# One transformer layer on one core: the prologue's loads and the SyncE queue in another order

## The chip, the cores and the metric

The kernel runs on one core of a Trainium2 chip. The metric is device time in microseconds of one execution. The core has five engines that run their own instruction streams: TensorE (PE), VectorE (DVE), ScalarE (ACT), GpSimd (POOL) and SyncE (SP). SP, ACT and POOL issue the DMAs.

## The reference

Two batches of 1024 tokens with 256 features, 16 heads of 16, a feed-forward of 1024. A time step gives a scale and a shift for the normalised input; attention has an additive bias (2 x 16 x 1024 x 1024 floats, 134 MB, the bulk of what is read) and a mask. In short:

```python
emb = silu(sin_emb(timestep)) @ W_ada + b_ada
scale, shift = split(emb)
x = ln(src) * (1 + scale) + shift
q, k, v = x @ Wq + bq, x @ Wk + bk, x @ Wv + bv        # 16 heads of 16
scores = q @ k.T / sqrt(16) + attention_bias
probs = softmax(where(src_mask, -inf, scores))
x = x + (probs @ v) @ Wo + bo
h = ln(x) * g2 + beta2
return x + gelu2(h @ W1 + b1) @ W2 + b2
```

## The kernel before

Tokens lie on the 128 partitions in 8 tiles per batch; a group is 4 tiles (512 tokens), so there are four groups k = 0 to 3, two for each batch. Every engine's order of work is written out by hand, and semaphores tie the streams together.

**Prologue.** SP issues the time step, W_ada, x of batch 0, six constants, x of batch 1 and both masks. POOL issues Wq, Wk, Wv, and later six loads for the feed-forward (L313). DVE computes the angle of the time embedding (to L408), ACT its sine and exponential, DVE the silu (L428 to L431), and PE the modulation for both batches (L498, from `w_ada`). DVE takes moments of x (`moments`, L414), aggregates them (L421), and `modulate(k)` turns a group of x into the modulated x1 in place (L444 to L455: a reciprocal, the modulation with its bias, then four tiles times scale, then four tiles plus shift). ACT takes the square root of the variances (`deviation`), then issues the eight bias tiles of head 0.

**Groups.** For each group PE transposes x1 (L509), ACT copies it (`copy_xT`), PE projects q and k in four blocks n = 0 to 3 (L523, two PSUM banks in turn, so block n needs the residue of block n - 2), and then projects v (L241). Each block of q and k is split into three bf16 parts: ACT makes the first (L360), DVE the residue (L480), ACT the second (L349), and DVE (batch 0, L464) or POOL (batch 1, L660) the third. DVE's stream for a group begins, before any residue, with the whole `modulate(k + 1)`. SP stores the parts to DRAM (L299, three stores a block) behind `store_x1`, which stores x1 plus the output bias, an add that POOL makes (L654) in a single buffer: add k waits until store k - 1 has landed. At k = 2 SP also loads the stacked q and k of heads 0 and 1 (`load_stacks`). ACT turns the masks into floats between its other work, six tiles beside each group (`convert_mask`, L342).

**Heads.** For each of 32 heads and each of 8 query tiles: PE makes scores (L770), DVE subtracts and takes the minimum (L679) from the bias tile in `ring`, to which POOL has added the mask (L640, seven tiles of eight; PE adds the other), ACT exponentiates (L721), PE transposes the probabilities (L781), ACT and DVE copy these to SBUF (L742, L697), PE multiplies with v (L794). `ring` holds eight tiles, one head: SP reloads a tile (L203) when PE has transposed it. Head 1's bias is loaded by SP's second block, after all part stores have landed, and PE waits for the same before head 1. After the heads comes the feed-forward.

Of the kernel before, what the change touches and what calls it, by code (L numbers as in the profile page):

```python
# [28 lines left out]
B, S, D, H, F = 2, 1024, 256, 16, 1024  # L29
HD = D // H  # L30
U = B * H
T = S // P
DC = D // P
FC = F // P
GT = 4
GN = GT * P
NG = S // GN
MASKS_BESIDE = -(-B * S // P // (B * NG - 1))
QK = 2 * DC
# [35 lines left out]
def layer_kernel(nc, a, out):  # L75
# [8 lines left out]
    with ctx:  # L84
# [112 lines left out]

        shifted = sem("shifted")
        stacks_in = [sem(f"stacks_in{i}") for i in range(2)]

# [59 lines left out]
        @block.sync  # L260
        def _(sp):
            for dst, src in early_loads:

                sp.dma_start(dst, src, allow_slow_non_contiguous=True).then_inc(early_in, 16)
            sp.dma_start(w_ada, as_chunks("W_ada")).then_inc(w_ada_in, 16)
            for b in range(B):
                sp.dma_start(x1[:, b, :, :], a["x"][b, :, :].rearrange("(t p) d -> p t d", p=P))\
                  .then_inc(x_in_ready[b], 16)
                for dst, src in (const_loads if b == 0 else []):
                    sp.dma_start(dst, src, allow_slow_non_contiguous=True).then_inc(consts_in, 16)  # L270
            for b in range(B):
                sp.dma_start(mask_u8[b], a["mask"][b, :, :].rearrange("(t p) k -> p t k", p=P))\
                  .then_inc(mask_in[b], 16)

            def store_x1(k):
                b, g = divmod(k, NG)
                sp.wait_ge(x1_b_o_ready, k + 1)
                sp.dma_start(x1_dram[b, g * GN:(g + 1) * GN, :].rearrange("(c p) d -> p c d", p=P),
                             x1_b_o[:, :, :]).then_inc(x1_saved, 16)

            store_x1(0)
            for k in range(B * NG):
                b, g = divmod(k, NG)
                if k + 1 < B * NG:
                    store_x1(k + 1)
                if k == NG:

                    for s in range(2):
                        for n in range(QK):
                            sp.wait_ge(parts_saved[s][n], stored_parts(NG // 2))  # L290
                    load_stacks(sp, 0, 0)
                    load_stacks(sp, 1, 1)
                for n in range(QK):

                    sp.wait_ge(part3_ready[b], QK * g + n + 1)
                    dst = (q_parts, k_parts)[n // DC]
                    first_head = b * H + (n % DC) * (H // DC)
                    for part in range(PARTS):
                        sp.dma_start(dst[first_head:first_head + H // DC, part, :, g * GN:(g + 1) * GN],  # L299
                                     qk_parts[k % 2][:, n, part, :]).then_inc(parts_saved[k % 2][n], 16)  # L300

        @block.gpsimd
        def _(pool):
            for w, name in ((w_q, "Wq"), (w_k, "Wk"), (w_v, "Wv")):
                pool.dma_start(w, as_chunks(name)).then_inc(w_in, 16)

            pool.memset(v_st[:, :, :, :], 0.0).then_inc(pool_step, 1)
            pool.wait_ge(pool_step, 1)
            pool.memset(v_st[:, :, :, HD:HD + 1], 1.0)
            pool.wait_ge(consts_in, 16 * len(const_loads))  # L310
            pool.tensor_copy(ident_bf[:, :], ident[:, :]).then_inc(fixed_ready, 1)
            for dst, src in ffn_loads:
                pool.dma_start(dst, src, allow_slow_non_contiguous=True).then_inc(ffn_w_in, 16)  # L313

        @block.scalar
        def _(act):
# [9 lines left out]
            deviation(0)  # L326
            for t in range(T):
                load_bias(act, 0, t)
            act.wait_ge(w_in, 16 * 3)
# [21 lines left out]

            copy_xT(0)
            act.wait_ge(b_qs_ready, 1)
            for k in range(B * NG):
# [14 lines left out]
                second_part(k, QK - 1)  # L369
                convert_mask(MASKS_BESIDE * k + QK, MASKS_BESIDE * (k + 1))  # L370
                if k == B * NG - 2:

                    act.activation(e_neg, e_neg, ACT.Exp)

        @block.vector
        def _(dve):
# [33 lines left out]

            def moments(b):
                dve.wait_ge(x_in_ready[b], 16)
                for t in range(T):
                    last = nc.vector.bn_stats(stats[:, b, t, :], x1[:, b, t, :])  # L414
                return last

            def variance(b):

                step(moments(b))
                for t in range(T):  # L420
                    last = nc.vector.bn_aggr(mean_var[:, b, t, :], stats[:, b, t, :])  # L421
                step(last)
                nc.vector.tensor_scalar(mean_var[:, b, :, 1], mean_var[:, b, :, 1], EPS, None, ALU.add)\
                  .then_inc(var_ready, 1)

            dve.wait_ge(en_ready, 1)

# [3 lines left out]
            nc.vector.tensor_copy(silu_wide, silu.rearrange("p (c o) -> p c o", o=1)  # L431
                                  .broadcast_to([P, DC * B, P])).then_inc(silu_ready, 1)
            dve.wait_ge(consts_in, 16 * len(const_loads))
            nc.vector.tensor_scalar(b_qs, b_q, HD ** -0.5, None, ALU.mult).then_inc(b_qs_ready, 1)
            variance(0)

            def modulate(k):

# [14 lines left out]
                step(last)  # L453
                for t in tiles:
                    last = nc.vector.scalar_tensor_tensor(  # L455
# [10 lines left out]

            modulate(0)
            for k in range(B * NG):
                b, g = divmod(k, NG)
                if g == 0 and b + 1 < B:  # L470
                    variance(b + 1)
                if k + 1 < B * NG:
                    modulate(k + 1)
                for n in range(QK):
# [8 lines left out]
                    if b == 0 and n > 0:  # L483
                        third_part(k, n - 1)
                if k + 1 < B * NG:
                    save_v(dve, k)
# [49 lines left out]
        probs_ready = sem("probs_ready")  # L536
        pt_ready = [sem(f"pt_ready{i}") for i in range(2)]
        act_saved, dve_saved = sem("act_saved"), sem("dve_saved")
# [5 lines left out]
        pts = [big[:, i, :, :] for i in range(2)]  # L544
        HALF = T // 2

# [70 lines left out]
        def _(sp):  # L617
            def head(u, parity, ahead=True):
                for t in range(T):

                    sp.wait_ge(pt_ready[1], T + T * u - T + t + 1)
                    load_bias(sp, u, t)
                    if t == 5 and ahead:

                        sp.wait_ge(scores_ready, T * u)
                        load_stacks(sp, u + 1, 1 - parity)

            for s in range(2):
                for n in range(QK):
                    sp.wait_ge(parts_saved[s][n], stored_parts(NG * B // 2))  # L630
            head(1, 1)
            head_pairs(sp, 2, U - 2, head)
# [124 lines left out]
        def _(pe):  # L757
# [68 lines left out]

            for s in range(2):
                for n in range(QK):
                    pe.wait_ge(parts_saved[s][n], stored_parts(NG * B // 2))
            head(1, 1, 0, before=1)  # L830
# [436 lines left out]
```

## Time and profile before

| | |
|---|---|
| median of three runs | 720.01 us (719.32 to 720.2) |
| the profiled execution's own time | 719.79 us |
| its span, first to last instruction | 718.0 us |
| mean granted TensorE clock | 0.983 |
| busy share of the span | PE 94%, ACT 80%, POOL 78%, DVE 76% |
| granted clock in 40 slices of 18 us, in tenths | 9799989999999999999999999999999999999999 |
| bytes moved | 172.58 MB, mean 240 GB/s |

Busy time of PE counts matmuls whose ends are modelled. The clock is the share of full speed that was granted: 0.5 is the lower level, 1.2 GHz, and 1 the higher, 2.4 GHz; a slice is a mean over both. The heads run from about 85 to 597 us of the span, the groups ahead of them, the feed-forward behind them.

### The profile page before, as it was taken

Reading aid. Unit: us, or ns where it says so; the run is one execution under the profiler, and the core shown is the slowest. Engines: PE = TensorE matmul, PEld = TensorE weight load, DVE = VectorE, ACT = ScalarE, POOL = GpSimd, SP = SyncE. Lnnn points to the kernel's source line nnn. Section 1 sums busy time; section 2 is a strip of 40 time slices with the busy share of each in tenths; the row PEclk is TensorE's granted clock in tenths of the full one; section 3 lists DMA queues with packets and bytes.
Section 4 is the critical chain, followed back from the end, with each engine's and each line's share of the span. In section 5 each row is a group of like instructions: output and inputs, shape, how many; then the busy total and the mean of one; then the engine's idle time right before and its main releaser. Section 6 shows DMA issues by size and latency. Waiting matters only on the chain.

```text
span 718.0 us, 17425 instructions
## 1 busy us (share of the span) xinstructions
PE 675.7 (94%) x5640; PEld 473.9 (66%) x5640; DVE 546.5 (76%) x1005; ACT 577.0 (80%) x824; POOL 558.2 (78%) x290
## 2 busy tenths in 40 slices
PE   3678879999999999999999999999999998899997
PEld 1336546666666666666666666666666666789897
DVE  4775678888888888888888888888888886576331
ACT  2368678989999899899989989999899996877550
POOL 3124969999999989998989899998999955183490
PEclk9799989999999999999999999999999999999999
DMA  8956589998999999899999999999999870000001
GB/s 273 367 194 207 171 268 317 301 305 289 294 294 286 315 314 298 288 290 301 286 314 315 292 300 295 298 278 303 304 316 300 284 230 7 0 1 30 31 1 59
DMA packets 68445, 172.58 MB, mean 240 GB/s; under 512 B 9409, under 2 KB 26305, under 8 KB 68417
## 3 DMA queue, kind: packets, MB, share of 16 engines
q1 hardware_dynamic: 66304, 164.86, 71.1%
q10 hardware_dynamic: 1152, 4.19, 1.5%
q0 software_dynamic: 960, 3.15, 1.2%
q8 instruction: 17, 0.28, 0.2%
q14 instruction: 12, 0.09, 0.0%
HBM read 161.69 MB, written 10.49 MB: 240 GB/s over the span
## 4 chain that ended last, share of the span: by engine, by line
PE 56%; POOL 24%; issue 7%; DVE 6%; ACT 3%; DMA 2%; DVEq 0%; SPq 0%; POOLq 0%; ACTq 0%
POOL ring L640 23%; PE banks L781 18%; PE banks L770 9%; PE banks L794 9%; PE banks L1196 6%; PE banks L1182 5%; DVE big L697 2%; PE banks L523 2%; PE banks L767 1%; DMA ring<-in_bias 1%; PE banks L1159 1%; DVE ring L679 1%; PE banks L241 1%; PE banks L498 1%; PE banks L580 1%
## 5 line engine op out<-in xcount | busy, mean ns | idle before, releaser
L640 POOL TENSOR_TENSOR ring<-ring,neg_mask 128x1024 f32<-128x1024 f32 x224 | 472.5, 2145 | 39.1 <-DMA ring<-in_bias 39.0
L679 DVE CUSTOM_DVE_ANT_0 ring<-banks,ring 128x1024 f32<-128x1024 f32 x256 | 312.1, 1220 | 72.8 <-issue 59.6
L721 ACT ACTIVATE ring<-ring,neg_max 128x1024 f32<-128x1024 f32 x256 | 294.8, 1152 | 37.8 <-DVE neg_max L679 30.5
L781 PEld LDWEIGHTS banks<-ident,ring 128*128 128x128 f32 x2048 | 237.5, 141 | 66.5 <-DVE big L697 15.2
L781 PE MATMUL banks<-ident,ring 128*128 128x128 f32 x2048 | 269.4, 275 | 4.4 <-DVE big L697 1.7
L742 ACT ACTIVATE big<-banks 128x512 f32<-128x512 f32 x320 | 181.9, 589 | 14.8 <-PE banks L781 14.8
L770 PE MATMUL banks<-k_st,q_st 128*128 128x512 bf16 x512 | 154.1, 383 | 3.9 <-DVE neg_max L679 2.0
L794 PE MATMUL banks<-big,v_st 128*32 128x256 f32 x2048 | 136.4, 385 | 0.0
L697 DVE COPY big<-banks 128x512 f32<-128x512 f32 x192 | 130.9, 682 | 2.6 <-PE banks L781 2.6
L794 PEld LDWEIGHTS banks<-big,v_st 128*32 128x32 f32 x2048 | 53.7, 109 | 43.5 <-issue 21.0
L770 PEld LDWEIGHTS banks<-k_st,q_st 128*128 128x128 bf16 x512 | 42.5, 98 | 52.1 <-DVE neg_max L679 36.2
L931 POOL TENSOR_TENSOR gated_lo<-unsplit,gated_hi 128x512 fp32r<-128x512 f32 x32 | 41.1, 1297 | 42.6 <-ACT gated_hi L1001 41.4
L523 PE MATMUL banks<-big 128*128 128x512 f32 x64 | 33.7, 680 | 7.8 <-DVE big L480 7.0
L654 POOL TENSOR_TENSOR x_b_o<-ctx_all,b_o_row 128x1024 f32<-128x1024 f32 x4 | 9.4, 2352 | 37.0 <-DVE ctx_all L455 20.1
L1099 DVE SCALAR_TENSOR_TENSOR unsplit<-banks,cols,sig 128x512 f32<-128x512 f32 x32 | 23.7, 750 | 16.3 <-ACT sig L996 16.1
L996 ACT ACTIVATE sig<-banks,cols 128x512 f32<-128x512 f32 x32 | 21.9, 689 | 13.3 <-PE banks L1182 13.1
L523 PEld LDWEIGHTS banks<-big 128*128 128x128 f32 x64 | 13.4, 218 | 25.9 <-issue 15.2
L1110 DVE TENSOR_TENSOR v_all<-banks,v_all 128x512 f32<-128x512 f32 x8 | 5.5, 689 | 26.1 <-PE banks L1196 21.3
L1001 ACT ACTIVATE gated_hi<-unsplit 128x512 fp32r<-128x512 f32 x32 | 20.0, 625 | 3.3 <-DVE unsplit L1099 3.3
L1182 PE MATMUL banks<-hT_hi,w_hi 128*128 128x512 f32 x64 | 20.0, 393 | 1.6 <-DVE unsplit L1099 1.6
L679 DVE DVE_READ_ACCUMULATOR2_ANT neg_max<- 128x1 f32 x256 | 21.1, 82 | 0.0
L1182 PE MATMUL banks<-hT_lo,w_hi 128*128 128x512 f32 x64 | 19.7, 390 | 0.0
(126 smaller groups left out, 541.7 us busy)
## 6 DMA issues: line engine op xcount, KB each, us to landing
ring<-in_bias SPq DMA_DIRECT2D x248, 512.0 KB, 4.9
q_st<-q_parts SPq DMA_DIRECT2D x64, 96.0 KB, 4.3
ring<-in_bias ACTq DMA_DIRECT2D x8, 512.0 KB, 16.3
k_st<-k_parts SPq DMA_DIRECT2D x64, 64.0 KB, 4.1
k_st<-k_parts SPq DMA_DIRECT2D x32, 96.0 KB, 4.2
ctx_all<-in_x SPq DMA_DIRECT2D x2, 1024.0 KB, 9.3
big<-in_mask SPq DMA_DIRECT2D x2, 1024.0 KB, 20.3
w<-in_W POOLq DMA_DIRECT2D x2, 1024.0 KB, 13.6
```

Source lines behind the costliest of these rows:

```text
L523: last = nc.tensor.matmul(banks[:, 2 + n % 2, :], w[:, kc, c * P:(c + 1) * P], xT[k % 2][:, kc, :], start=(kc == 0), stop=(kc == DC - 1))
L640: pool.tensor_tensor(ring[:, t, :], ring[:, t, :], neg_mask[:, bass.ds(u // H, 1), t, :].rearrange("p o k -> p (o k)"), ALU.add).then_inc( ...
L679: nc.vector.tensor_tensor_reduce(out=ring[:, t, :], in0=banks[:, s:s + 2, :].rearrange("p b n -> p (b n)"), in1=ring[:, t, :], scale=-1.0, ...
L697: nc.vector.tensor_copy(pts[parity][:, HALF:T, t * P:(t + 1) * P], banks[:, pt_bank(1, t), :].rearrange("p (k q) -> p k q", k=HALF))\
L721: act.activation(ring[:, t, :], ring[:, t, :], ACT.Exp, scale=-1.0, bias=neg_max[:, parity, t:t + 1]).then_inc(probs_ready, 1)
L742: act.activation(pts[parity][:, half * HALF:(half + 1) * HALF, t * P:(t + 1) * P], banks[:, pt_bank(half, t), :].rearrange("p (k q) -> p k ...
L770: last = nc.tensor.matmul(banks[:, s + c, :], q_st[:, parity, t * P:(t + 1) * P], k_st[:, parity, c * 512:(c + 1) * 512], start=t not in P ...
L781: last = nc.tensor.transpose(banks[:, pt_bank(half, t), k * P:(k + 1) * P], ring[:, t, kt * P:(kt + 1) * P], ident[:, :])
L794: last = nc.tensor.matmul(banks[VW * j:VW * (j + 1), 6, 0:QW], v_st[:, parity, kt, :], pts[parity][:, kt, j * QW:(j + 1) * QW], start=(kt ...
L931: pool.tensor_tensor(gated_lo[g][:, f, :], unsplit[:, f % STAGED, :], gated_hi[g][:, f, :].bitcast(F32), ALU.subtract)\
L1182: last = nc.tensor.matmul(banks[:, f % UP_BANKS, :], (w_1_hi, w_1_lo)[left][:, kc, f * P:(f + 1) * P], (hT_hi, hT_lo)[right][b][:, DC * g ...
L1196: last = nc.tensor.matmul(banks[:, UP_BANKS + i, j * D:(j + 1) * D], (gated_hi[g], gated_lo[g])[left][:, f, t * P:(t + 1) * P], (w_2_hi, w ...
```

## The change

Loads: SP issues x of batch 0 ahead of W_ada, then the constants, x of batch 1 and the mask of batch 0; the mask of batch 1 goes behind the first `store_x1`. POOL issues Wq, Wk and Wv only when x of batch 0 has landed, and the six feed-forward loads only when two groups of x1 are complete. ACT issues four bias tiles of head 0 after the first copies of xT and the other four at the end of group 0.

DVE: the moments of four tiles of batch 0 come before the wait for ACT's exponential, the rest after the silu. `modulate` is cut into `scale_x1` and `shift_x1`; for groups 2 and 3 they follow the residues of blocks 0 and 1 of the group before.

SP: `load_stacks` of head 1 moves from k = 2 to k = 3. Bias tiles 0 to 3 of head 1 are loaded between the last part stores (k = 3), and its other four in the second block, ahead of the wait for the parts. PE waits before head 1 for the parts of one buffer alone.

```diff
-            sp.dma_start(w_ada, as_chunks("W_ada")).then_inc(w_ada_in, 16)
-            for b in range(B):
+            def load_x(b):
                 sp.dma_start(x1[:, b, :, :], ...).then_inc(x_in_ready[b], 16)
-                for dst, src in (const_loads if b == 0 else []):
-                    sp.dma_start(dst, src, allow_slow_non_contiguous=True).then_inc(consts_in, 16)
-            for b in range(B):
+            def load_mask(b):
                 sp.dma_start(mask_u8[b], ...).then_inc(mask_in[b], 16)
+            load_x(0)
+            sp.dma_start(w_ada, as_chunks("W_ada")).then_inc(w_ada_in, 16)
+            for dst, src in const_loads:
+                sp.dma_start(dst, src, allow_slow_non_contiguous=True).then_inc(consts_in, 16)
+            load_x(1)
+            load_mask(0)
...
             store_x1(0)
+            load_mask(1)
             for k in range(B * NG):
...
                     load_stacks(sp, 0, 0)
+                if k == NG + 1:
                     load_stacks(sp, 1, 1)
                 for n in range(QK):
+                    if k == B * NG - 1:
+                        sp.wait_ge(pt_ready[1], T + n + 1)
+                        load_bias(sp, 1, n)
                     sp.wait_ge(part3_ready[b], QK * g + n + 1)
...
         def _(pool):
+            pool.wait_ge(x_in_ready[0], 16)
             for w, name in ((w_q, "Wq"), (w_k, "Wk"), (w_v, "Wv")):
...
+            pool.wait_ge(x1_ready, NG)
             for dst, src in ffn_loads:
...
             deviation(0)
-            for t in range(T):
-                load_bias(act, 0, t)
             act.wait_ge(w_in, 16 * 3)
...
             copy_xT(0)
+            for t in range(HALF):
+                load_bias(act, 0, t)
             act.wait_ge(b_qs_ready, 1)
...
                 convert_mask(MASKS_BESIDE * k + QK, MASKS_BESIDE * (k + 1))
+                for t in range(HALF, T if k == 0 else HALF):
+                    load_bias(act, 0, t)
...
-            def moments(b):
+            def moments(b, tiles):
...
+            moments(0, range(GT))
             dve.wait_ge(en_ready, 1)
...
+            variance(0, GT)
             dve.wait_ge(consts_in, 16 * len(const_loads))
             nc.vector.tensor_scalar(b_qs, b_q, HD ** -0.5, None, ALU.mult).then_inc(b_qs_ready, 1)
-            variance(0)
...
-            modulate(0)
+            scale_x1(0)
+            shift_x1(0)
             for k in range(B * NG):
...
-                if k + 1 < B * NG:
-                    modulate(k + 1)
+                if k == 0:
+                    scale_x1(1)
+                    shift_x1(1)
                 for n in range(QK):
...
                     if b == 0 and n > 0:
                         third_part(k, n - 1)
+                    if n < 2 and 0 < k < B * NG - 1:
+                        (scale_x1, shift_x1)[n](k + 1)
...
-            def head(u, parity, ahead=True):
-                for t in range(T):
+            def head(u, parity, ahead=True, first=0):
+                for t in range(first, T):
...
+            head(1, 1, first=QK)
             for s in range(2):
                 for n in range(QK):
                     sp.wait_ge(parts_saved[s][n], stored_parts(NG * B // 2))
-            head(1, 1)
...
             head(0, 0, 0, before=0)
-            for s in range(2):
-                for n in range(QK):
-                    pe.wait_ge(parts_saved[s][n], stored_parts(NG * B // 2))
+            for n in range(QK):
+                pe.wait_ge(parts_saved[0][n], stored_parts(NG * B // 2))
```

## Rows read from the trace of the kernel before

**Rows 1.** Windows, two heads: us, busy by engine (instructions), clock, DMA share, GB/s.

```profile
400.00:431.60 31.60, 31.50 (x301) 21.18 (x296) 27.13 (x49) 28.74 (x42) 28.98 (x15) 1.00 0.92 299
```

**Rows 2.** Timeline, 0 to 36 us: start, length, engine, line, what, count, idle before.

```profile
2.15 0.48 SPq L267 DMA_DIRECT2D ctx_all<-in_x  x1
...
9.45 0.17 DVE L428 TENSOR_SCALAR big<-big 128x4 f32<-128x4 f32 x1 [1.79 <-ACT big L320]
...
10.55 5.65 PE L498 MATMUL banks<-big 128*128 128x512 f32 x8 [10.55 <-DVE big L431]
...
14.11 2.70 DVE L414 BATCH_NORM_STATS2 big<-ctx_all 128x6 f32<-128x256 f32 x8
...
17.73 3.77 ACTq L203 DMA_DIRECT2D ring<-in_bias  x8
...
18.20 0.69 DVE L447 TENSOR_TENSOR big<-banks,big 128x512 f32<-128x512 f32 x1
18.21 0.72 POOL L313 DMA_DIRECT2D cols<-in_beta  x1
...
20.96 1.67 DVE L455 SCALAR_TENSOR_TENSOR ctx_all<-ctx_all,big 128x256 f32<-128x256 f32 x4
...
22.74 1.94 PE L509 MATMUL banks<-ident,ctx_all 128*128 128x128 f32 x8 [6.54 <-issue]
...
25.45 10.25 PE L523 MATMUL banks<-big 128*128 128x512 f32 x16 [0.78 <-ACT big L335]
...
30.03 0.75 DVE L480 SCALAR_TENSOR_TENSOR big<-banks,big 128x512 f32<-128x512 f32 x1 [0.61 <-ACT big L360]
```

**Rows 3.** Timeline, groups 1 and 2, 39 to 68 us.

```profile
39.87 3.60 PE L523 MATMUL banks<-big 128*128 128x512 f32 x8
...
41.79 0.69 ACT L360 ACTIVATE odd_parts<-banks,big 128x512 bf16<-128x512 f32 x1
41.94 2.35 POOL L654 TENSOR_TENSOR x_b_o<-ctx_all,b_o_row 128x1024 f32<-128x1024 f32 x1 [16.87 <-DMA x_dram<-x_b_o]
42.24 2.20 DVE L448 TENSOR_SCALAR big<-big 128x256 f32<-128x256 f32 x1
...
48.57 5.40 PE L523 MATMUL banks<-big 128*128 128x512 f32 x8 [5.10 <-DVE big L480]
...
58.13 3.60 PE L523 MATMUL banks<-big 128*128 128x512 f32 x8
...
63.63 3.70 PE L523 MATMUL banks<-big 128*128 128x512 f32 x8 [1.90 <-DVE big L480]
```

**Rows 4.** Timeline, group 3 to head 2, by engine.

```profile
63.00 2.36 POOL L654 TENSOR_TENSOR x_b_o<-ctx_all,b_o_row 128x1024 f32<-128x1024 f32 x1 [12.71 <-DVE ctx_all L455]
...
71.50 7.14 PE L523 MATMUL banks<-big 128*128 128x512 f32 x16
...
85.50 1.04 PE L781 MATMUL banks<-ident,ring 128*128 128x128 f32 x8
...
93.31 2.77 SPq L203 DMA_DIRECT2D ring<-in_bias  x6
...
96.72 12.59 POOL L640 TENSOR_TENSOR ring<-ring,neg_mask 128x1024 f32<-128x1024 f32 x6 [7.80 <-DMA ring<-in_bias]
...
97.27 1.14 PE L781 MATMUL banks<-ident,ring 128*128 128x128 f32 x8 [0.43 <-ACT ring L721]
...
103.09 1.94 PE L781 MATMUL banks<-ident,ring 128*128 128x128 f32 x8 [1.67 <-DVE big L697]
...
120.37 1.09 PE L781 MATMUL banks<-ident,ring 128*128 128x128 f32 x8
```

**Rows 5.** DMA issues, 0 to 110 us: KB each, median us from issue to landing.

```profile
ctx_all<-in_x SPq DMA_DIRECT2D x2, 1024.0 KB, 9.3
...
big<-in_W_ada SPq DMA_DIRECT2D x1, 512.0 KB, 4.6
```

**Rows 6.** The masks' loads (line L272): issue to landing.

```profile
DMA to landing us min/median/max: 13.5/20.3/27.0
```

More of the change, by code:

```diff
@@ L34 @@
 FC = F // P
+HALF = T // 2
 GT = 4
@@ L198, in layer_kernel @@
         shifted = sem("shifted")
+        pt_ready = [sem(f"pt_ready{i}") for i in range(2)]
         stacks_in = [sem(f"stacks_in{i}") for i in range(2)]
@@ L409, in _, with variance @@
               .then_inc(angle_ready, 1)
-            def moments(b):
+            def moments(b, tiles):
                 dve.wait_ge(x_in_ready[b], 16)
-                for t in range(T):
+                for t in tiles:
                     last = nc.vector.bn_stats(stats[:, b, t, :], x1[:, b, t, :])
                 return last
-            def variance(b):
-                step(moments(b))
+            def variance(b, first=0):
+                step(moments(b, range(first, T)))
                 for t in range(T):
@@ L432, in _, with scale_x1 @@
                                   .broadcast_to([P, DC * B, P])).then_inc(silu_ready, 1)
+            variance(0, GT)
             dve.wait_ge(consts_in, 16 * len(const_loads))
             nc.vector.tensor_scalar(b_qs, b_q, HD ** -0.5, None, ALU.mult).then_inc(b_qs_ready, 1)
-            variance(0)
-            def modulate(k):
+            def scale_x1(k):
                 b, g = divmod(k, NG)
@@ L453, in modulate, with shift_x1 @@
                 step(last)
-                for t in tiles:
+            def shift_x1(k):
+                b, g = divmod(k, NG)
+                for t in range(g * GT, (g + 1) * GT):
                     last = nc.vector.scalar_tensor_tensor(
@@ L536, in layer_kernel @@
         probs_ready = sem("probs_ready")
-        pt_ready = [sem(f"pt_ready{i}") for i in range(2)]
         act_saved, dve_saved = sem("act_saved"), sem("dve_saved")
@@ L544, in layer_kernel @@
         pts = [big[:, i, :, :] for i in range(2)]
-        HALF = T // 2
         ctxT_ready = sem("ctxT_ready")
@@ L617, in _ @@
         def _(sp):
-            def head(u, parity, ahead=True):
-                for t in range(T):
+            def head(u, parity, ahead=True, first=0):
+                for t in range(first, T):
                     sp.wait_ge(pt_ready[1], T + T * u - T + t + 1)
```

## The prediction

> **What bounds the kernel now.** I read the windows first. In the middle of the run a stretch of 31.60 us holds the matmuls of two heads (2 x 148 by the code, 301 there), and PE is busy for 31.50 of it at clock 1.00 [rows 1]. So a head costs PE 15.8 us and nothing else can shorten it: masks on POOL, the bias stream and DVE follow PE there. The change touches nothing in a head. What it can move is the moment from which PE runs without a gap. The timeline shows that moment: up to it PE has pieces of work with gaps, 6.54 us before the first transposes [rows 2], 5.10 and 1.90 us in the splits of q and k [rows 3], 1.67 us and more before head 1 [rows 4]; from head 2 (first transposes at 120.37) on it is back to back. So I follow one time from checkpoint to checkpoint: first transposes of x (22.74), start of group 1 (39.87), of group 2 (58.13), x1 complete (63.00, where POOL's add is released), head 1 (103.09), head 2 (120.37). What head 2 gains, the end gains. In the first 16 matmuls of L523 PE also ran at the lower of its two clocks (1.2 of 2.4 GHz) for most of the time: 10.25 us, against 7.14 us for the same 16 at 71.50 [rows 2, 4]; the page's line of granted clocks has its lowest slice there, 0.7 from 18 to 36 us.
>
> **Step 1, x first.** Before, DVE took the moments of x only after the activation of the time embedding (14.11), and L447, the first step that needs the modulation matmuls, began at 18.20 [rows 2]. Now four of the eight tiles come in DVE's wait for ACT before L428, 1.79 us long. Eight take 2.70, four 1.35, so x must have landed by 8.05 to cost nothing. Its DMA takes the place of W_ada's, some 0.47 us ahead of its own 2.15 [rows 2], so it is issued at 1.68. W_ada's half as many bytes landed in 4.6 us in company of Wq, Wk and Wv; x took 9.3 behind them all [rows 5]. Those three now wait for x. I take 5.5 us (near W_ada's row, as x is alone), landing at 7.2. Ends: 4.6 gives nothing more, 9.3 lands at 11.0 and makes all that follows 2.9 us late. W_ada lands behind it, before the matmuls at 10.55, and Wq to Wv, issued from 7.2 on, have until the projections.
> The other four moments, eight aggregates, root and reciprocal then take DVE from 10.5 to some 13.2 (1.35, 0.7, 0.2, 0.2, with gaps; the aggregates and roots are estimates from the space between 16.81 and 18.20 in [rows 2]). The modulation's matmuls, 8 in 5.65 us from 10.55, give batch 0 after four: 13.4 by their mean, 14.0 as I take it, since PE comes out of a pause and the early ones are the slow ones; 16.2 is the outer end. So L447 goes from 18.20 to 14.0, and the first transposes from 22.74 to 18.5: **4.2 us earlier** (2.0 to 4.8).
>
> **Step 2, group 0.** Unchanged, DVE still does variance(1) and modulates group 1 (twice 1.67 in four STT, as L455, and 2.70 for moments, with aggregates 6.8 us) ahead of the first residue. It did so from 22.6 to 29.4, and L480 came at 30.03, waiting for ACT. Now DVE is free at 25.3. PE pauses 2.2 us instead of 6.54 ahead of the transposes; the pause of 1.90 before 63.63 was followed by 3.70 us for 8 matmuls (full rate), the one of 5.10 before 48.57 by 5.40 (half at first) [rows 3]. I take full rate; then the first two projections are ready when DVE is, the first residue ends at 26.05, two more projections (3.60 for 8, the row at 39.87) and 4.2 for transposes and v (35.70 to 39.87) follow: group 1 begins at 33.9 instead of 39.87, **6.0 us earlier**. At half rate the shift remains 4.2, which is the lower end. Four bias loads issued by ACT between the copies of xT and the first part cost 1.9 us (8 in 3.77 [rows 2]) and are covered by the first projections.
>
> **Step 3, group 1.** Before, DVE modulated group 2 ahead of the splits and PE stood for 5.10 us [rows 3]. Now the first residue goes ahead, scale_x1(2) follows, then the second residue, a third part and shift_x1(2). But the other four bias loads are issued by ACT just before its first part of group 1, and nothing covers them: ACT was back to back there (41.79, 1.92 behind the start of the group), so the part comes at 33.9+1.9+1.9 = 37.7. Part 0.69, residue 0.75: 39.2. Reciprocal 0.2, L447 0.69, L448 0.3 (estimate, half of L447's 512 columns), four STT 1.67: 42.1. Residue 0.75, third part 0.7, shift 1.67: 45.3. Transposes and v 4.2: group 2 at 49.6 instead of 58.13, **8.5 us earlier** (2.5 more).
> L448 took 2.20 us in this place, and it ended with POOL's add (41.94 for 2.35) [rows 3]. That add will stand elsewhere: POOL now issues the six late weight loads (0.72 each [rows 2]) only when group 1's x1 is ready (25.3), and ahead of all its adds. So add 0 runs at 30 to 32, the store behind it, and add 1 waits for that store to land, 37 to 38 by a landing of some 5 us, ending about 40, where L448 begins at 40.1. I take no cost; the ends are 0 and 1.9.
> The Trainium skill's page "SBUF — State Buffer", section "Who interferes with whom", calls the port pair that VectorE and GpSimd share an exclusive lock: the one that comes second stands until the first is done. By that rule the loss would return in whole if add 1 started just ahead of L448, and the sum would be 707.2 instead of 705.3. The trace agrees: 2.20 us, ending 0.15 behind the add.
>
> **Step 4, group 2 and x1.** Group 3's modulation goes between the splits as well. Projection 1.9, part 0.69, residue 0.75, scale 1.67, residue 0.75, shift 1.67: x1 complete 7.6 us after the group's start, 57.2, where it was 4.9 after it (63.00). So **2.7 of the 8.5 are given back** on POOL's path: 5.8 earlier. PE in return does not stand 1.90 us.
>
> **Step 5, head 0 and head 1.** POOL, released at 63.00, worked without a gap to 88.92 (96.72 less its idle 7.80) through its add, eight third parts and seven masks: 25.9 us. Then it waited 7.80 us for head 1's bias, issued at 93.31 behind all part stores, usable 3.4 us later. Now four tiles are issued as head 0's transposes free the ring, from about 1.5 us after they begin, each followed by three part stores (about 2.2 us by the spacing that SP had, an estimate); tile 0 lands before POOL is done, the others come faster than its 2.1 us a mask. So POOL goes on: 57.2+25.9+4.2 (two masks, 12.59 for six)+2.1 (from two masks, 100.92, to 103.09) = 89.4 for head 1's transposes. PE's side: group 3 starts 12.2 after group 2 (7.6 and 4.3, and the pause left), 61.8; 14.0 to head 0's first transposes (71.50 to 85.50), 75.8; 12.9 to the end of the last (97.27+1.14), and up to 0.9 to the next, 89.6 [rows 4]. Both limits meet; I take 89.8, with 0.2 for residues that now wait for POOL's third parts. Head 1 is **13.3 us earlier**.
> Head 1 to head 2 took 17.3 instead of 15.8 us, as PE came out of its pause at half rate (1.94 us for eight transposes that took 1.04 at 85.50). Without the pause **1.5 more**: 14.8, call it 14.7 as the 0.1 is within my reading.
>
> **Sum.** 4.2 + 1.8 + 2.5 - 2.7 + 7.5 + 1.4 = 14.7. The profiled execution took 719.79 (span 718.0 and 1.8 around it): 705.1. The median shown is 0.2 above it: 705.3.
>
> **Rivals.**
> (a) Low clock and the port. PE falls to half rate in the 2.2 us pause (1.67 us ahead of head 1 was followed by half rate, so a short pause proves nothing) and L448 meets POOL: 1.8 + 1.9 lost, 709.0. For it: both were seen here. Against: head 1's start is partly set by POOL, and the pause at 63.63 did no harm.
> (b) Head 1's bias doesn't come early. SP works in order: if a part store in k = 3 waits for a third part, or load_stacks(1), now ahead of these, is late, the loads slip to where they were. Then only the 5.8 us of x1 stay: 714.0. Against: SP needs 4 x 2.2 us in a time in which POOL needs 13.
> (c) The slower side: the mask of batch 1. Its load moves behind store_x1(0), which waits for POOL's late add; it is issued at 32.7 instead of 11. ACT needs it in group 1 for its ninth conversion, at 43.7 by the steps above. So it decides from 11.0 us of landing on. The two masks took 13.5 and 27.0 [rows 6]. At 13.5 ACT stands 2.5 us, 707.8; at 27.0 it stands 16.0, and with 14.7 gained the result is 721.3, slower than before. For it: bias tiles and late weights, over 4 MB, move into the same time. Against: the 27.0 were behind the bias and a whole queue; by then the queue of SP holds only the store. I estimate 8 to 9 us.
> (d) The loop takes it back: POOL or the bias stream trails PE in the steady heads. A stall of 0.5 us in each of 30 heads would make it 720. Against: PE has 0.1 us idle in 31.60 [rows 1], and the phase of bias to PE is set anew in each head by PE's own transposes.
>
> **How the numbers follow.** Forecast 0.58, and its own range is 701 to 709 (x late 2.9, port 1.9 above; modulation matmuls by their mean and shorter ACT issues below). (a) 0.24, (b) 0.10, (c) 0.05 on its slower side, (d) 0.03. A measurement of this kernel tells about 0.2% from no change. Faster: 0.58+0.24+0.10 = 0.92; same 0.03 (d); slower 0.05 (c). The range reaches to (b): 700.5 to 714, and leaves out (c), (d) and the tails.
>
> **What would show it.** Step 1: L447 at 14, first L509 at 18.5. Step 2: group 1 near 34, the granted clock near 1 around 20 us. Step 3: no 5 us pause of PE before 48, L448 at 0.3 us or at 2; ACT's first part of group 1 behind four issues. Step 4: POOL's fourth add 7.6 us behind group 2's start. Step 5: POOL without idle between its last third part and head 1's first mask, and PE without half rate in head 1. The prediction is wrong if ACT waits for in_mask, if head 1's first mask waits for DMA, or if PE's idle share in the heads is above 0.3%.

## The result and the profile after

The changed kernel takes 713.46 us (median of 4 runs, 712.87 to 714.68) against 719.71 of the kernel before on the same chip: ratio 0.9915 [0.9898, 0.9932]. The forecast was 705.3. It is faster, by 0.85% where 2% was forecast.

| | before | after |
|---|---|---|
| the profiled execution's own time, us | 719.79 | 712.87 |
| its span, us | 718.0 | 711.1 |
| mean granted TensorE clock | 0.983 | 0.997 |
| busy share: PE, ACT, POOL, DVE | 94, 80, 78, 76% | 94, 81, 79, 77% |

Lines have moved: L536 is the transposes of x1 (before L509), L550 the projections (L523), L806 the transposes of the probabilities (L781), L466 and L467 the first steps of the modulation (L447, L448), L478 its shift, L487 the third part on DVE, L665 the mask on POOL (L640), L679 its add (L654), L205 the bias load (L203). The first view is the timeline of PE in the kernel after, with POOL's fourth add, which starts when x1 is complete: start, length, engine, line, what, count, idle before and what ended it. It answers to [rows 2 to 4].

```profile
18.75 1.06 PE L536 MATMUL banks<-ident,ctx_all 128*128 128x128 f32 x8 [2.68 <-issue]
...
34.02 3.60 PE L550 MATMUL banks<-big 128*128 128x512 f32 x8
...
50.08 3.67 PE L550 MATMUL banks<-big 128*128 128x512 f32 x8
...
58.22 2.36 POOL L679 TENSOR_TENSOR x_b_o<-ctx_all,b_o_row 128x1024 f32<-128x1024 f32 x1 [8.10 <-DVE ctx_all L478]
...
77.49 1.04 PE L806 MATMUL banks<-ident,ring 128*128 128x128 f32 x8
...
92.19 1.06 PE L806 MATMUL banks<-ident,ring 128*128 128x128 f32 x8 [1.36 <-DVE big L722]
...
113.39 1.09 PE L806 MATMUL banks<-ident,ring 128*128 128x128 f32 x8 [0.94 <-DVE big L722]
```

| checkpoint, us | before | predicted | after |
|---|---|---|---|
| first transposes of x1 | 22.74 | 18.5 | 18.75 |
| group 1 | 39.87 | 33.9 | 34.02 |
| group 2 | 58.13 | 49.6 | 50.08 |
| x1 complete (POOL's fourth add) | 63.00 | 57.2 | 58.22 |
| head 0, first transposes | 85.50 | 75.8 | 77.49 |
| head 1 | 103.09 | 89.8 | 92.19 |
| head 2 | 120.37 | 105.7 | 113.39 |

Read the last two columns downwards. Up to x1 the forecast holds to 1.0 us; it is 2.4 us off at head 1 and 7.7 at head 2. Behind head 2 nothing differs: 718.0 - 120.37 = 597.6 before, 711.1 - 113.39 = 597.7 after. So the missing 7.7 us lie ahead of head 2, and 5.3 of them between head 1 and head 2, which took 21.2 us instead of 15.9.

The second view is the windows of the kernel after: stretch, us, busy time (instructions) of PE, its weight loads, DVE, ACT and POOL, clock, DMA share, GB/s. The last row answers to [rows 1].

```profile
79.00:91.00 12.00, 11.20 (x72) 6.97 (x70) 10.76 (x20) 11.84 (x17) 9.43 (x6) 1.00 0.78 257
91.00:103.00 12.00, 8.39 (x73) 5.00 (x74) 5.95 (x11) 6.34 (x9) 8.46 (x4) 1.00 1.00 315
...
400.00:431.60 31.60, 31.50 (x298) 21.16 (x297) 27.14 (x49) 28.75 (x41) 30.47 (x16) 1.00 0.93 300
```

In the middle of the run PE is still busy for 31.50 of 31.60 us. From 91 to 103, in head 1, PE and POOL are idle for 30% of the time, DVE and ACT for half of it, and the DMA engines alone are full (share 1.00). The third view, timelines of SP and then POOL in that place, tells why.

```profile
65.41 1.29 SPq L212 DMA_DIRECT2D q_st<-q_parts  x3
...
76.38 1.51 SPq L212 DMA_DIRECT2D q_st<-q_parts  x3
77.93 1.83 SPq L212 DMA_DIRECT2D k_st<-k_parts  x4
79.80 0.42 SPq L205 DMA_DIRECT2D ring<-in_bias  x1
80.27 2.34 SPq L313 DMA_DIRECT2D q_parts<-odd_parts  x3
82.66 0.51 SPq L205 DMA_DIRECT2D ring<-in_bias  x1
83.21 1.91 SPq L313 DMA_DIRECT2D q_parts<-odd_parts  x3
85.16 0.69 SPq L205 DMA_DIRECT2D ring<-in_bias  x1
...
88.12 0.50 SPq L205 DMA_DIRECT2D ring<-in_bias  x1
...
90.90 1.01 SPq L205 DMA_DIRECT2D ring<-in_bias  x2
```

```profile
84.46 2.14 POOL L665 TENSOR_TENSOR ring<-ring,neg_mask 128x1024 f32<-128x1024 f32 x1 [0.31 <-DMA ring<-in_bias]
87.90 2.14 POOL L665 TENSOR_TENSOR ring<-ring,neg_mask 128x1024 f32<-128x1024 f32 x1 [1.30 <-DMA ring<-in_bias]
91.83 2.14 POOL L665 TENSOR_TENSOR ring<-ring,neg_mask 128x1024 f32<-128x1024 f32 x1 [1.79 <-DMA ring<-in_bias]
95.17 2.13 POOL L665 TENSOR_TENSOR ring<-ring,neg_mask 128x1024 f32<-128x1024 f32 x1 [1.20 <-DMA ring<-in_bias]
98.81 4.22 POOL L665 TENSOR_TENSOR ring<-ring,neg_mask 128x1024 f32<-128x1024 f32 x2 [1.51 <-DMA ring<-in_bias]
104.99 29.43 POOL L665 TENSOR_TENSOR ring<-ring,neg_mask 128x1024 f32<-128x1024 f32 x14 [1.96 <-DMA ring<-in_bias]
```

POOL, which [rows 4] show waiting once for 7.80 us, now waits for bias ahead of every mask of head 1 except inside the pair at 98.81. Since each of the first five masks starts when its tile has landed, its start less the start of its load is the time of that load: 4.7, 5.2, 6.7, 7.1 and 7.9 us (84.46 - 79.80, and so on). From the first to the fifth mask 14.35 us pass, where POOL needs four times 2.14. Of these, 11.10 are the spacing of the loads (79.80 to 90.90) and 3.25 the growth of the landing time. So 2.5 us are lost to spacing and 3.25 to landing.

### The profile page after: what moved, and what is told of

The parts are those of the page before. It is cut to its first block, busy times and chain, and to the rows that moved or that the text cites. A ratio compares the mean times of both kernels' runs of the same rounds, so it can differ in the third digit from the quotient of the medians.

```text
span 711.1 us, 17423 instructions
## 1 busy us (share of the span) xinstructions
PE 670.8 (94%) x5640; PEld 469.3 (66%) x5640; DVE 548.8 (77%) x1005; ACT 576.9 (81%) x824; POOL 558.6 (79%) x290
## 4 chain that ended last, share of the span: by engine, by line
POOL 43%; PE 36%; issue 8%; DVE 5%; DMA 4%; ACT 3%; SPq 1%; POOLq 0%; DVEq 0%; ACTq 0%
POOL ring L665 41%; PE banks L806 10%; PE banks L1220 6%; PE banks L1206 5%; PE banks L795 5%; PE banks L819 5%; DMA big<-in_mask 2%; PE banks L1183 1%; DVE big L722 1%; DMA ring<-in_bias 1%; PE banks L792 1%; DMA x_dram<-x_b_o 1%; POOL x_b_o L679 1%; DVE ring L704 1%; POOL big L685 1%
## 5 line engine op out<-in xcount | busy, mean ns | idle before, releaser
L665 POOL TENSOR_TENSOR ring<-ring,neg_mask 128x1024 f32<-128x1024 f32 x224 | 472.5, 2145 | 36.4 <-DMA ring<-in_bias 36.4
L806 PEld LDWEIGHTS banks<-ident,ring 128*128 128x128 f32 x2048 | 235.8, 140 | 70.1 <-DVE big L722 16.1
L806 PE MATMUL banks<-ident,ring 128*128 128x128 f32 x2048 | 268.8, 274 | 6.7 <-ACT ring L746 2.6
L550 PE MATMUL banks<-big 128*128 128x512 f32 x64 | 29.7, 604 | 5.7 <-DVE big L505 4.8
L550 PEld LDWEIGHTS banks<-big 128*128 128x128 f32 x64 | 11.4, 190 | 21.7 <-issue 11.0
L679 POOL TENSOR_TENSOR x_b_o<-ctx_all,b_o_row 128x1024 f32<-128x1024 f32 x4 | 9.4, 2358 | 20.8 <-DMA x_dram<-x_b_o 12.6
L704 DVE DVE_READ_ACCUMULATOR2_ANT neg_max<- 128x1 f32 x256 | 21.2, 83 | 0.0
L356 ACT ACTIVATE neg_mask<-big 128x1024 bf16<-128x1024 uint8 x16 | 16.6, 1051 | 4.1 <-DMA big<-in_mask 4.1
```

What stands on the lines that cost most here:

```text
L550: last = nc.tensor.matmul(banks[:, 2 + n % 2, :], w[:, kc, c * P:(c + 1) * P], xT[k % 2][:, kc, :], start=(kc == 0), stop=(kc == DC - 1))
L665: pool.tensor_tensor(ring[:, t, :], ring[:, t, :], neg_mask[:, bass.ds(u // H, 1), t, :].rearrange("p o k -> p (o k)"), ALU.add).then_inc( ...
L704: nc.vector.tensor_tensor_reduce(out=ring[:, t, :], in0=banks[:, s:s + 2, :].rearrange("p b n -> p (b n)"), in1=ring[:, t, :], scale=-1.0, ...
L806: last = nc.tensor.transpose(banks[:, pt_bank(half, t), k * P:(k + 1) * P], ring[:, t, kt * P:(kt + 1) * P], ident[:, :])
```

## The experiments

Two theories for the part that is missing. **Queue:** the three part stores between two loads take SP's time, so loads come too far apart. **Bytes:** the stores' transfers take DMA engines' time from the bias that follows. Rival: **prologue**, that what was left undone ahead of head 0 (port, mask) is the larger part. "Head 2" below is the start of its first transposes, as in the table.

**Stores behind head 1's bias.** The last group's part stores leave the loop and follow the loads of heads 2 to 5, one block behind each.

```diff
                 for n in range(QK):
...
-                    sp.wait_ge(part3_ready[b], QK * g + n + 1)
-                    ...
+                    if k < B * NG - 1:
+                        store_parts(sp, k, n)      # the same wait and three stores
...
             head(1, 1, first=QK)
+            for n in range(QK):
+                head(2 + n, n % 2)
+                store_parts(sp, B * NG - 1, n)
             for s in range(2):
...
-            head_pairs(sp, 2, U - 2, head)
+            head_pairs(sp, 2 + QK, U - 2, head)
```

> The changed kernel, with the twelve part stores of k = 3 taken out from between head 1's bias loads: three each go behind the bias loads of heads 2 to 5. Theory A (stores and bias loads share SP's stream, by issue time or by bytes): POOL's first six masks of head 1 follow one another without waiting, head 1's first transposes at about 91.3 us, head 2's at 107 to 108 instead of 113.4; time 707 us. Theory B (the bias stream alone, with the stacks, fills the DMA engines when heads 0 and 1 reload the ring, stores or not): head 1 to head 2 still takes about 20 us; time 712 or more.

Measured: 707.58 us, 0.9819 [0.9791, 0.9847]. Timeline of SP, POOL and PE, then the window:

```profile
78.97 8.04 SPq L205 DMA_DIRECT2D ring<-in_bias  x6
...
83.87 12.67 POOL L674 TENSOR_TENSOR ring<-ring,neg_mask 128x1024 f32<-128x1024 f32 x6
...
91.06 1.06 PE L815 MATMUL banks<-ident,ring 128*128 128x128 f32 x8 [0.44 <-DVE big L731]
...
106.60 1.09 PE L815 MATMUL banks<-ident,ring 128*128 128x128 f32 x8
```

```profile
79.00:91.00 12.00, 10.88 (x68) 6.75 (x68) 11.66 (x21) 11.89 (x18) 12.00 (x8) 1.00 0.91 306
```

Six loads in 8.04 us, six masks in 12.67 without a wait, head 2 at 106.60: 6.8 us of the 7.7. The stores, with their issues and their bytes, are the cause; the prologue is not the larger part. (A little of the 6.8 is this execution's prologue: x1 is complete 0.2 us sooner, and the first load comes at 78.97 instead of 79.80.) Heads 5 and 6 pay some of it back (16.96 and 16.04 us instead of 15.8), where SP stands at the wait for all parts to land.

**Issues alone, bytes alone.** On the kernel just shown, behind each of four loads of bias: either five stores of 16 KB, or one store of 384 KB, to a scratch tensor that nothing reads.

```diff
+                    else:
+                        sp.wait_ge(part3_ready[b], QK * g + n + 1)
+                        for i in range(5):                                   # issues
+                            sp.dma_start(scratch[n, i*HD:(i+1)*HD, 0:GN], ...)
...
+                        sp.dma_start(scratch[n, :, :], qk_parts[k % 2][:, n, :, :]...)   # bytes
```

> As e1_stores_after, and between head 1's first four bias loads SP issues five small stores to an unused buffer each time (16 rows of 1 KB, 80 KB a tile instead of 384 KB): SP's issue time stays, four fifths of the bytes go. If SP's issue time delayed the bias (theory A1), loads stay 2.6 to 2.8 us apart and the time is 711 to 714 us. If the bytes did (theory A2), it is within 1.5 us of e1_stores_after, 707 to 708.

> As e1_stores_after, and between head 1's first four bias loads one store of 384 KB to an unused buffer is issued each time (3 KB rows): the bytes stay, two of three issues go. A1 (issue time): loads about 1.2 us apart where the ring is free, 707 to 709 us. A2 (bytes ahead of each load in the queue): 711 to 714 us, and each load still lands 5 to 8 us after its issue.

Measured: issues 711.35 us, 0.987 [0.985, 0.989], head 2 at 110.26; bytes 711.44 us, 0.9863 [0.9844, 0.9881], head 2 at 110.98. First the kernel with the issues (timeline, window), then that with the bytes:

```profile
79.75 2.57 SPq L326 DMA_DIRECT2D scratch<-odd_parts  x5
...
87.81 4.39 POOL L681 TENSOR_TENSOR ring<-ring,neg_mask 128x1024 f32<-128x1024 f32 x2 [2.00 <-DMA ring<-in_bias]
```

```profile
79.00:91.00 12.00, 10.66 (x66) 6.53 (x66) 10.41 (x18) 11.67 (x17) 9.88 (x7) 1.00 0.58 181
```

```profile
85.52 1.86 SPq L207 DMA_DIRECT2D ring<-in_bias  x2
...
85.30 2.14 POOL L680 TENSOR_TENSOR ring<-ring,neg_mask 128x1024 f32<-128x1024 f32 x1 [1.01 <-DMA ring<-in_bias]
```

```profile
79.00:91.00 12.00, 11.24 (x71) 7.12 (x71) 10.68 (x20) 11.69 (x17) 9.57 (x6) 1.00 0.93 311
```

The two show the two losses apart. With issues alone the DMA engines have a share of 0.58: they idle while SP issues. With bytes alone the loads are close together (the fifth at 85.52) and the engines full (0.93), but not with bias. Against the kernel without either, issues cost 3.7 us at head 2, bytes 4.4, both in the changed kernel 6.8, less than the sum. Both prices are upper ends. Five small stores held SP longer than three part stores: from the first load to the fifth 13.05 us pass (79.29 to 92.34) instead of 11.10. And the 4.4 is not all bytes: in that execution the first load itself came 1.8 us later.

**Head 1's bias behind all stores again**, with the rest of the change in place; and the other way round, **the bias ahead alone**, on the kernel before (the bias loads among the stores and PE's shorter wait; prologue, DVE and `load_stacks` as they were).

```diff
-                    if k == B * NG - 1:
-                        sp.wait_ge(pt_ready[1], T + n + 1)
-                        load_bias(sp, 1, n)
...
-            head(1, 1, first=QK)
             for s in range(2):
                 for n in range(QK):
                     sp.wait_ge(parts_saved[s][n], stored_parts(NG * B // 2))
+            head(1, 1)
```

> The changed kernel with this one part undone: head 1's eight bias tiles are loaded behind all part stores and behind the wait for them, as before. x1 is complete at 58.2 in the changed kernel; the kernel before took 40.1 us from there to head 1's transposes and 17.3 to head 2's, so 98.3 and 115.6: 715.5 us if bringing the bias ahead was worth 2 us, as the two traces say. If it is worth nothing or less, the time is that of the changed kernel (713.5) or below.

> The kernel before with one part of the change: head 1's first four bias tiles between the part stores of k = 3, PE's wait cut to one buffer. By the prediction's step 5 (bias tiles come as fast as POOL masks them) head 1 starts 5 to 6 us earlier: 713 to 715. By what e2 and e3 showed (a tile each 2.8 us, the last four behind them) the last masks of head 1 end when they ended before, about 109: 718 to 720.

Measured: bias late 719.51 us, 0.9984 [0.997, 0.9998], head 2 at 117.89; bias ahead alone 720.27 us, 0.9983 [0.997, 0.9996], head 2 at 120.25. Timelines, bias late first:

```profile
91.22 2.75 SPq L205 DMA_DIRECT2D ring<-in_bias  x6
...
94.52 12.59 POOL L661 TENSOR_TENSOR ring<-ring,neg_mask 128x1024 f32<-128x1024 f32 x6 [10.79 <-DMA ring<-in_bias]
...
100.87 1.94 PE L802 MATMUL banks<-ident,ring 128*128 128x128 f32 x8 [1.67 <-DVE big L718]
```

```profile
98.06 1.03 SPq L204 DMA_DIRECT2D ring<-in_bias  x2
...
99.41 1.06 PE L784 MATMUL banks<-ident,ring 128*128 128x128 f32 x8 [0.44 <-DVE big L700]
...
111.85 29.47 POOL L643 TENSOR_TENSOR ring<-ring,neg_mask 128x1024 f32<-128x1024 f32 x14 [2.23 <-DMA ring<-in_bias]
```

With the bias late, POOL is done early and then waits 10.79 us instead of 7.80: x1 came 5.2 us sooner, but the bias, behind SP's stream, only 2.1 (91.22 for 93.31). With the bias ahead alone, head 1 starts 3.7 us sooner (99.41) and head 2 at the old time, because its loads come between the stores at the same slow pace (11.4 us from the first at 86.68 to the fifth at 98.06), and POOL waits 2.23 us once more for the mask at 111.85. Each half gives less than 0.2%, both together 0.85%. The bias late is slower than either of its expectations (715.5 and 713.5). Its profiled execution is also the fastest of ten (717.32 us): that one gains 2.5 us at head 2, the median of the ten about 1.2; where the others lose the rest is not shown.

**The split of scale and shift alone**, on the kernel before.

```diff
-                if k + 1 < B * NG:
-                    modulate(k + 1)
+                if k == 0:
+                    scale_x1(1)
+                    shift_x1(1)
                 for n in range(QK):
...
+                    if n < 2 and 0 < k < B * NG - 1:
+                        (scale_x1, shift_x1)[n](k + 1)
```

> The kernel before with one part of the change: the modulation of groups 2 and 3 cut in two and put between the splits. By the prediction's step 3 and 4 group 2 starts about 4.5 us earlier than 58.13, x1 is complete 1.8 us earlier than 63.0, and with head 1's bias still behind the stores the whole gains 1 to 2 us: 718 to 719. If SP's stream sets head 1, nothing comes of it: 720.

Measured: 721.04 us, 1.0 [0.9985, 1.0015]. Timeline:

```profile
61.47 2.36 POOL L662 TENSOR_TENSOR x_b_o<-ctx_all,b_o_row 128x1024 f32<-128x1024 f32 x1 [9.41 <-DVE ctx_all L459]
...
93.51 2.80 SPq L203 DMA_DIRECT2D ring<-in_bias  x6
```

x1 is complete 1.5 us sooner, and head 1's bias is issued at 93.51, as before at 93.31. What DVE and PE gain in the groups ends at SP's stream of stores.

**The prologue's rest.** Four kernels ask what the forecast still missed. One on the changed kernel moves the six feed-forward loads behind POOL's third add. One joins that to the stores behind head 1's bias, with tiles 4 to 7 of head 0 loaded by SP behind the mask of batch 1 and the wait for the parts moved ahead of heads 14 and 15, the first pair whose loads need them. One is the same with the feed-forward loads behind the first add. The last is the stores behind head 1's bias with the later wait alone.

```diff
-            pool.wait_ge(x1_ready, NG)
-            for dst, src in ffn_loads:
-                pool.dma_start(dst, src, ...).then_inc(ffn_w_in, 16)
...
                                    ALU.add).then_inc(x1_b_o_ready, 1)
+                if i == NG:          # i == 0 in the third
+                    for dst, src in ffn_loads:
+                        pool.dma_start(dst, src, ...).then_inc(ffn_w_in, 16)
...
             load_mask(1)
+            for t in range(HALF, T):
+                load_bias(sp, 0, t)
...
+            head_pairs(sp, 2 + QK, H - 2, head)
             for s in range(2):
...
-            head_pairs(sp, 2 + QK, U - 2, head)
+            head_pairs(sp, H - 2, U - 2, head)
```

> The changed kernel with one gate taken away: POOL issues the feed-forward loads behind its third add instead of ahead of the first, so the first add, store_x1(0), the second mask, store_x1(1) and all part stores come 4 us earlier. If SP's late stream made head 1's first bias load late (79.8 instead of 78.5), 1 to 2 us come back: 711.5 to 712.5. If the spacing of the loads alone counts, it stays at 713.5.

> e1_stores_after (part stores of k = 3 behind the bias loads of heads 2 to 5) with three more edits: SP's wait for all parts goes from ahead of head 6 to ahead of head 14 (heads 5 to 7 took 1.4 us too long in e1), POOL issues the feed-forward loads behind its third add instead of ahead of the first, and SP instead of ACT loads tiles 4 to 7 of head 0's bias. If what still holds head 1 back is SP's stream, which starts late because store_x1(1) waits for POOL, head 2 comes 1 to 3 us earlier than in e1 (107.5) and the loop gives 1.4: 703 to 705.5 us. If PE's and ACT's own chain holds it, only the loop's 1.4 comes: 706.

> e5_all_together with the feed-forward loads between POOL's first and second add. In e5 they ran from 46 to 60 us beside the part stores of k = 1, which landed late, so the stacks of head 0 were loaded at 65.5 and PE waited 3.3 us for them. Here they run while POOL waits for store_x1(0) anyway. If that contention held head 0 back, the stacks are loaded at 60 to 62, head 0's transposes begin at 75 to 76 instead of 78.8, head 2 at 105 to 106: 702.5 to 704 us. If SP's own issue time holds them, nothing moves: 706.5.

> e1_stores_after with one edit: SP's wait for all parts goes from ahead of head 6 to ahead of head 14. In e1 heads 5 to 7 took 16.96 and 16.04 us instead of 15.8, since SP stood at that wait while ring tiles were free. 1.4 us less: 706 us against e1's 707.6; every head 15.8 us. If the extra time came from the bytes of the late stores, it stays.

Measured, in that order: 713.6 us, 0.9891 [0.9857, 0.9924], head 2 at 114.98; 706.75, 0.9792 [0.9763, 0.9821], 108.16; 705.35 (704.18 to 706.25), 0.9773 [0.9759, 0.9788], 104.35; 708.46, 0.9818 [0.9804, 0.9832], 107.41. Timelines of the second and of the third:

```profile
70.19 1.87 PE L805 MATMUL banks<-k_st,q_st 128*128 128x512 bf16 x4 [3.26 <-issue]
...
85.64 12.65 POOL L672 TENSOR_TENSOR ring<-ring,neg_mask 128x1024 f32<-128x1024 f32 x6 [4.53 <-DMA ring<-in_bias]
```

```profile
63.57 1.29 SPq L212 DMA_DIRECT2D q_st<-q_parts  x3
...
75.01 1.04 PE L816 MATMUL banks<-ident,ring 128*128 128x128 f32 x8
...
78.39 6.37 SPq L205 DMA_DIRECT2D ring<-in_bias  x6
...
81.91 12.68 POOL L672 TENSOR_TENSOR ring<-ring,neg_mask 128x1024 f32<-128x1024 f32 x6 [0.23 <-DMA ring<-in_bias]
...
104.35 1.09 PE L816 MATMUL banks<-ident,ring 128*128 128x128 f32 x8
```

Against their expectations the second and the fourth are slower (706 us at most was expected of the one, 706 of the other), and the third is 1.4 us slower than its 702.5 to 704. Moving the feed-forward loads behind the third add sends them into the part stores: the stacks of head 0 are issued at 65.48 (66.74 in the first kernel) against 65.41 in the changed one, PE waits 3.26 us in the second, and head 0 starts at 78.66 and 78.83 against 77.49. That is so although in the first kernel SP's stores start at 32.09, 11.3 us sooner than in the changed one (43.34). Behind the first add they are out of the way: the stores start at 36.87, the stacks come at 63.57, bias at 78.39, head 0 at 75.01. That is 3.8 us sooner than in the second kernel, which differs in the place of these loads alone, and 2.5 us sooner than in the changed kernel, which differs in the other edits too. This is the fastest version, ahead of both kernels, and the one that reaches head 2 ahead of the forecast's moment (105.7). The later wait alone takes the two long heads away (every head 15.8), but its time is no better than without it (ratio 0.9818 for 0.9819); its profiled execution had a prologue 0.8 us later, so its worth stays open.

## Why the prediction was wrong

**Right: steps 1 and 2.** x was there at 7.44, L466 began at 14.22 (14.0 forecast), and the clock was full at the first transposes (1.06 us for eight). Timeline of the kernel after, DVE, POOL and ACT in order of time:

```profile
7.44 1.41 DVE L432 BATCH_NORM_STATS2 big<-ctx_all 128x6 f32<-128x256 f32 x4 [0.21 <-DMA ctx_all<-in_x]
...
14.22 0.69 DVE L466 TENSOR_TENSOR big<-banks,big 128x512 f32<-128x512 f32 x1 [1.28 <-PE banks L525]
...
36.51 0.67 ACT L376 ACTIVATE odd_parts<-banks,big 128x512 bf16<-128x512 f32 x1
...
38.83 0.29 DVE L467 TENSOR_SCALAR big<-big 128x256 f32<-128x256 f32 x1
...
40.96 2.35 POOL L679 TENSOR_TENSOR x_b_o<-ctx_all,b_o_row 128x1024 f32<-128x1024 f32 x1 [8.13 <-DMA x_dram<-x_b_o]
...
41.53 2.33 DVE L487 TENSOR_TENSOR odd_parts<-big,odd_parts 128x512 bf16<-128x512 f32 x1
...
43.78 1.66 DVE L478 SCALAR_TENSOR_TENSOR ctx_all<-ctx_all,big 128x256 f32<-128x256 f32 x4
...
46.36 1.06 ACT L356 ACTIVATE neg_mask<-big 128x1024 bf16<-128x1024 uint8 x1 [4.08 <-DMA big<-in_mask]
```

**Nearly right: steps 3 and 4.** Group 2 came 0.5 us late and x1 1.0. Two things that the prediction named as rivals happened in part, and one term of step 3 was too large. That term is the 1.9 us for ACT's four issues: they ran (34.09 to 35.99) beside two of ACT's conversions, so its first part came at 36.51 instead of 37.7, and DVE was 1.3 us ahead of the forecast at L467 (38.83 for 40.1). The port of (a): L467 took its 0.29, but POOL's second add came at 40.96 instead of 37 to 38, and so met the third part behind it, 2.33 us instead of 0.69, which put the shift some 1.7 us back. That group 2 is so near its 49.6 is luck, as the two errors offset each other. The Trainium skill's page "SBUF — State Buffer", section "Who interferes with whom", has the one that comes second stand until the first is done; the row agrees, as 41.53 + 2.33 ends 0.55 behind the add. The mask of (c): issued at 33.27, it took 13.0 us, ACT stood 4.08 for it; above the 11.0 from which the rival decides and near its middle case of 13.5. It cost some 0.7 us at x1: ACT carried its conversions into group 2, where x1 was complete 8.14 us behind the group's start; in the three kernels above that issue this mask at 21.2 to 21.7, ACT does not wait for it and the same stretch takes 7.4. The other half of (a), the low clock, didn't come in this execution: PE is at full rate at 18.75 and at 92.19.

**Small: step 5's head 0.** From group 3 to head 0 it took 14.7 us instead of 14.0 (PE waited 1.53 us for a residue, 1.14 before): 0.7 where the forecast had put 0.2 for POOL's third parts.

**The step that failed: step 5, "tile 0 lands before POOL is done, the others come faster than its 2.1 us a mask".** The stores' 2.2 us was a good estimate (2.34 and 1.91 in the rows), but it is already above the 2.1 us a mask that stands in the same sentence, and the load's own issue and the gaps come on top: spacing 2.78 us in the mean. And the landing was taken as 3.4 us from a load that stood behind a queue already empty; between part stores it grew from 4.7 to 7.9. The first load came at 79.80, 2.3 us behind the start of head 0's transposes rather than 1.5, since `load_stacks(1)` (76.38 to 79.76), behind stores that began when those of groups 0 and 1 had landed (65.41), still held SP. The kernels with issues alone and with bytes alone show that both are real (3.7 and 4.4 us at head 2, as upper ends), and the one without the stores that most of the missing part hangs on them: with them gone 6.8 of the 7.7 us come back.

**Rival (b)** gave 714.0 (714.2 by its own terms) and so the nearest time, but its mechanism isn't what happened: the loads did not slip to where they were (79.80, not 93). In the kernel that does put them there the time is 719.51: the 5.8 us of x1 that (b) kept are then worth about 1.2 us, as SP's stream, not POOL, then sets head 1. **(d)** did not come: 31.50 of 31.60 us, as before.

**The range** held the time, at its far end, and by luck: it had been stretched to 714 for (b), which is not what happened. The forecast's own range, 701 to 709, did not hold it. Two of the prediction's own signs of being wrong were met: ACT waited for the mask (4.08 us), and head 1's first mask waited for DMA, by 0.31 us, and each load behind it made POOL wait longer.

## What to carry to other kernels

When loads are threaded between stores on one queue, write down two rates beside the consumer's: the queue's issue time from one load to the next, with everything in between, and the DMA engines' share with the stores' bytes in it; a landing time taken from a quiet queue is neither. Find which stream is late next: here a faster prologue and an earlier bias were each worth under 0.2% alone, because SP's stores held both, the bias behind them in the one and between them in the other. And see beside which transfers a chain of stores will run, not only when it starts: with six weight loads moved from ahead of POOL's first add into the time of the part stores, the stores started 11.3 us sooner and head 0 came 1.2 us later; with the weight loads ahead of the stores again, behind the first add in the fastest version, the stores started 6.5 us sooner and head 0, with that version's other edits, came 2.5 us sooner.

## What was not expected of the hardware

The third part on DVE took 3.82 us at 29.56 in the kernel after, though POOL's add began only at 30.46: at 29.64 POOL was issuing a DMA (0.72 us). An issue alone does not do it: in the same kernel another third part, at 26.79 beside an issue of two loads (1.62 us), took 0.69. The kernels with issues alone and bytes alone show 3.82 and 3.83 in the same place, each time ending 0.56 or 0.57 us behind the add; why it stood before the add began is open. The idle time of PE ahead of the first transposes does not fix its clock: after 2.68 us eight took 1.06 (the 2.4 GHz level), after 2.47, in the kernel with the bias late and the same prologue, 1.94 (mostly the 1.2 GHz level), and its next 16 projections 9.08 us. That execution still had x1 complete at 57.81, and the kernel with issues alone, at the full clock and with POOL's second add at nearly the same moment (37.89, here 37.62), at 57.79: the low clock there cost nothing on the path.
